# Last stage of a graph network: inverse root by reciprocal, square root and a Newton step, with 16 units written out

### What does this kernel compute?

```python
x = _layernorm(x + L0_gnn(x, adj, ...))     # two graph layers, LSTMs over windows of 1 to 4 nodes
x = _layernorm(x + L1_gnn(x, adj, ...))
# L0_gnn: h = relu(adj @ (h W + b)) twice, then for p in 1..4 the last hidden state of an LSTM replaces rows
# L1_gnn, on 128 graphs x 128 nodes x 128 features:
agg = einsum('nm,bmd->bnd', A_hat, x)
h   = relu(batchnorm(agg.reshape(-1, d) @ W1.T + b1))    # 256 features
out = batchnorm(h @ W2.T + b2)                            # z2 below is this product
# _layernorm(x) = (x - mean) / sqrt(var + 1e-5) along the 128 features
```

### What does the change do?

Variance + eps goes through a reciprocal on VectorE, a square root on ScalarE and four small operations of a Newton step on GpSimd, in place of the power on GpSimd. The product with the negated mean stays there. Each set has its own semaphore for "normalized", and TensorE and the scalings wait for their own set. The 16 units are written out without loops, in an order fixed for each engine by a list: `s` statistics of a set, `v` the row terms of a unit, `z` a scaling, `r` a root, `t` the Newton step and the shift, `n` normalized rows of a set; the number is 4t + u, `a` and `b` are the sets. ScalarE makes 6 of the 32 scalings (one of them half a set, the other half by VectorE) and GpSimd 26; ScalarE normalizes 24 sets and VectorE 8. A small square root stands on ScalarE ahead of the stage.

```diff
+
+END_ORDER = {
+    "DVE":
+    ("s0a s0b v0 s1a s1b v1 s2a s2b s3a v2 s3b s4a s4b s5a v3 v4 s5b v5 n3b s6a s6b v6 n5b s7a s7b "
+     "s8a s8b v7 v8 s9a s9b n7b s10a v9 s10b s11a v10 s11b n9b v11 s12a s12b s13a v12 s13b n11b s14a "
+     "s14b v13 s15a s15b v14 v15 n13b n14b n15b "),
+    "ACT":
+    ("z0a z3a z1a z2a z4a r0 z5a n0a r1 n0b n1a r2 n1b r4 r3 n2a n2b r5 n3a n4a n4b r6 n5a r7 n6a r8 "
+     "n6b n7a n8b r9 n8a r10 r11 n9a n10a n10b r12 n11a r13 n12a n12b r14 n13a r15 n14a n15a "),
+    "POOL":
+    ("z1b z0b z2b z3b z4b t0 z6a z6b t1 z7b z5b z8a t2 z8b t3 z9a z7a t4 t5 z10b z9b z10a t6 z12a "
+     "z11b t7 z12b t8 z11a z14a z13b t9 z13a t10 z15a t11 z14b z15b t12 t13 t14 t15 "),
+}
+
+
+def end_steps(engine):
+
+    for word in END_ORDER[engine].split():
+        unit = int(word[1:].rstrip("ab"))
+        yield word[0], unit // 4, unit % 4, "ab".index(word[-1]) if word[-1] in "ab" else None
+
...
-        y_norm = [sem(f"y_normed{u}") for u in range(4)]
-        y_second = {u: sem(f"y_second_set_normed{u}") for u in BY_VECTOR}
-        y_last = sem("y_last_normed")
-        y_here = sem("y_normed_by_vector")
+        y_stats = [sem(f"y_stats{u}") for u in range(4)]
+        y_veps = [sem(f"y_veps{u}") for u in range(4)]
+        y_inverse = [sem(f"y_inverse{u}") for u in range(4)]
+        y_root = [sem(f"y_root{u}") for u in range(4)]
+        y_norm = [[sem(f"y_normed{n}{u}") for u in range(4)] for n in range(2)]
         y_half = sem("first_graphs_scaled")
         y_out = sem("y_stored")
-        y_shift = [sem(f"y_shift{u}") for u in range(4)]
+        y_shift = [sem(f"y_newton_step{u}") for u in range(4)]
...
         def scale_z2(eng, n, t, u):
-
-            eng.wait_ge(y_full[u], 2 * t + 1)
-            eng.tensor_scalar(scaled[u][:, n, :],
-                              z[:, bass.ds(8 * t + (2 * u + n), 1), 0, :].rearrange("p o n -> p (o n)"),
-                              small[:, 1:2], small[:, 2:3], ALU.mult, ALU.add).then_inc(y_scaled[n][u], 1)
+            if t:
+                eng.wait_ge(y_full[u], 2 * (t - 1) + n + 1)
+            eng.tensor_scalar(scaled[u][:, n, :], z[:, 8 * t + 2 * u + n, 0, :], small[:, 1:2], small[:, 2:3],
+                              ALU.mult, ALU.add).then_inc(y_scaled[n][u], 1)
 
...
-            for u in range(4):
-                scale_z2(pool, 1, 0, u)
-
-            def row_powers(t, u, at=slice(0, GB), seen=0):
-
-                first_twice = 1 if u == 0 and not seen and not (isinstance(t, int) and t == 0) else 0
-                done = t + 1 + first_twice + seen
-                pool.wait_ge(y_mom[u], 2 * done)
-                nc.gpsimd.tensor_tensor(rstd[u][:, at], veps[u][:, at], neg_half[:, at], ALU.pow).then_inc(y_rstd[u], 1)
-                pool.wait_ge(y_rstd[u], done)
-                row_shift(u, at).then_inc(y_shift[u], 1)
-
-            row_powers(0, 0, slice(0, 4))
-            row_powers(0, 0, slice(4, 8), 1)
-            for u in range(1, 4):
-                row_powers(0, u)
-            scale_z2(pool, 1, 1, 3)
-            for t in range(1, LAST + 1):
-                for u in range(4):
-                    if t < LAST and u > 0:
-                        pool.wait_ge(y_mom[u], 2 * (t + 1))
-                        scale_z2(pool, 1, t + 1, u)
-                    row_powers(t, u)
+
+            def newton_and_shift(t, u):
+
+                pool.wait_ge(y_root[u], t + 1)
+                nc.gpsimd.tensor_tensor(mean_rstd[u], rstd[u], rstd[u], ALU.mult).then_inc(y_shift[u], 1)
+                pool.wait_ge(y_shift[u], 5 * t + 1)
+                nc.gpsimd.tensor_tensor(inverse[u], mean_rstd[u], veps[u], ALU.mult).then_inc(y_shift[u], 1)
+                pool.wait_ge(y_shift[u], 5 * t + 2)
+                nc.gpsimd.tensor_scalar(mean_rstd[u], inverse[u], -0.5, 1.5, ALU.mult, ALU.add).then_inc(y_shift[u], 1)
+                pool.wait_ge(y_shift[u], 5 * t + 3)
+                nc.gpsimd.tensor_tensor(rstd[u], mean_rstd[u], rstd[u], ALU.mult).then_inc(y_shift[u], 1)
+                pool.wait_ge(y_shift[u], 5 * t + 4)
+                row_shift(u, slice(0, GB)).then_inc(y_shift[u], 1)
+
+            for kind, t, u, n in end_steps("POOL"):
+                if kind == "z":
+                    scale_z2(pool, n, t, u)
+                else:
+                    newton_and_shift(t, u)
...
             def rows_out(t, u, x1_there=()):
-                pe.wait_ge(y_norm[u], t + 1)
-                if u in BY_VECTOR:
-                    pe.wait_ge(y_second[u], t + 1)
                 for n in range(2):
                     to = row_bank[u][n]
-                    if isinstance(t, int) and (t, u, n) == (0, 0, 0):
+                    if t:
+                        pe.wait_ge(y_norm[n][u], t)
+                    if (t, u, n) == (0, 0, 0):
                         pe.wait_ge(y_half, 1)
                     else:
                         pe.wait_ge(y_scaled[n][u], t + 1)
                     for b in range(4):
-                        if isinstance(t, int) and (t, u, n, b) == (0, 0, 0, 2):
+                        if (t, u, n, b) == (0, 0, 0, 2):
                             pe.wait_ge(y_scaled[0][0], 1)
...
-            with pe.Fori(1, HALVES // 4) as t:
+            for t in range(1, LAST + 1):
                 for u in range(4):
                     rows_out(t, u)
 
@@ -1110,51 +1116,27 @@
             with act.Fori(1, CHUNKS // TURN) as c:
                 relus(c)
 
-            def normed_rows(t, u, sets=range(2)):
-                for n in sets:
+            activation(small[:, 4:5], small[:, 4:5], ACT.Sqrt)
+
+            act.wait_ge(sem_bn2, 3)
+            for kind, t, u, n in end_steps("ACT"):
+                if kind == "z":
+                    if t:
+                        act.wait_ge(y_full[u], 2 * (t - 1) + n + 1)
+                    at = slice(BANK // 2 if (t, u, n) == (0, 0, 0) else 0, BANK)
+                    activation(scaled[u][:, n, at], z[:, 8 * t + 2 * u + n, 0, at], ACT.Identity, bias=small[:, 2:3],
+                               scale=small[:, 1:2]).then_inc(y_scaled[n][u], 1)
+                elif kind == "r":
+                    act.wait_ge(y_inverse[u], t + 1)
+                    activation(rstd[u], inverse[u], ACT.Sqrt).then_inc(y_root[u], 1)
+                else:
+                    act.wait_ge(y_shift[u], 5 * t + 5)
                     for b in range(4):
-                        at = z[:, bass.ds(8 * t + (2 * u + n), 1), 1, b * P:(b + 1) * P]
-                        ins = activation(at.rearrange("p o n -> p (o n)"), row_bank[u][n][:, b * P:(b + 1) * P],
-                                         ACT.Identity, bias=mean_rstd[u][:, 4 * n + b:4 * n + b + 1],
+                        ins = activation(z[:, 8 * t + 2 * u + n, 1, b * P:(b + 1) * P],
+                                         row_bank[u][n][:, b * P:(b + 1) * P], ACT.Identity,
+                                         bias=mean_rstd[u][:, 4 * n + b:4 * n + b + 1],
                                          scale=rstd[u][:, 4 * n + b:4 * n + b + 1])
-                return ins
-
-
-            def sets_here(u):
-                return range(1) if u in BY_VECTOR else range(2)
-
-            act.wait_ge(sem_bn2, 3)
-            def scale_here(n, t, u):
-                act.wait_ge(y_full[u], 2 * t + 1)
-                activation(scaled[u][:, n, :], z[:, 8 * t + 2 * u + n, 0, :], ACT.Identity, bias=small[:, 2:3],
-                           scale=small[:, 1:2]).then_inc(y_scaled[n][u], 1)
-
-
-            act.wait_ge(y_full[0], 1)
-            activation(scaled[0][:, 0, BANK // 2:BANK], z[:, 0, 0, BANK // 2:BANK], ACT.Identity, bias=small[:, 2:3],
-                       scale=small[:, 1:2]).then_inc(y_scaled[0][0], 1)
-            for n, t, u in ((0, 0, 1), (0, 0, 2), (0, 0, 3), (0, 1, 0), (1, 1, 0), (0, 1, 1)):
-                scale_here(n, t, u)
-            for n in range(2):
-                act.wait_ge(y_shift[0], n + 1)
-                ins = normed_rows(0, 0, (n,))
-            ins.then_inc(y_norm[0], 1)
-            scale_here(1, 1, 1)
-            scale_here(0, 1, 2)
-            for u in range(1, 4):
-                act.wait_ge(y_shift[u], 1)
-                normed_rows(0, u, sets_here(u)).then_inc(y_norm[u], 1)
-            with act.Fori(1, LAST) as t:
-                for u in range(4):
-                    act.wait_ge(y_shift[u], t + 1 + (u == 0))
-                    normed_rows(t, u, sets_here(u)).then_inc(y_norm[u], 1)
-                    if u == 1:
-                        act.wait_ge(y_full[0], 2 * t + 3)
-                        activation(scaled[0][:, 1, :], z[:, bass.ds(8 * t + 9, 1), 0, :].rearrange("p o n -> p (o n)"),
-                                   ACT.Identity, bias=small[:, 2:3], scale=small[:, 1:2]).then_inc(y_scaled[1][0], 1)
-            for u in range(4):
-                act.wait_ge(y_shift[u], LAST + 1 + (u == 0))
```

(103 more changed lines are left out.)

### What did one profiled run look like?

The page is one execution under the profiler, slowest core; times in us unless marked ns, Lnnn a source line. Parts: engine busy times, 40 slices in busy tenths (PEclk is TensorE's granted clock), DMA queues, the critical chain, the costliest instruction groups (busy, mean ns, idle before and its releaser), DMA issues.

```text
span 786.7 us, 15588 instructions
## 1 busy us (share of the span) xinstructions
PE 752.9 (96%) x5092; PEld 525.2 (67%) x5092; DVE 714.9 (91%) x1619; ACT 609.6 (77%) x1201; POOL 106.4 (14%) x113
## 2 busy tenths in 40 slices
PE   8999999999999999999999999999999898999873
PEld 6677777777677767777777777767776475444552
DVE  5888989899999999999999999999999999788997
ACT  4778687878787877787878778787878785699587
POOL 0000100000000000000000000000000100178586
PEclk9999999999999999999999999999999999999988
DMA  5000010100101010101010101010000010045355
GB/s 205 27 28 28 0 56 27 49 34 28 55 29 55 27 53 27 53 27 53 27 53 27 53 27 53 27 55 27 27 28 28 1 55 27 33 161 182 107 188 214
DMA packets 17694, 44.46 MB, mean 57 GB/s; under 512 B 2032, under 2 KB 3184, under 8 KB 17520
## 3 DMA queue, kind: packets, MB, share of 16 engines
q1 hardware_dynamic: 17504, 43.81, 15.6%
q10 hardware_dynamic: 144, 0.07, 0.0%
HBM read 27.09 MB, written 16.78 MB: 56 GB/s over the span
## 4 chain that ended last, share of the span: by engine, by line
PE 81%; DVE 10%; DMA 3%; POOL 2%; ACT 2%; issue 1%; SPq 1%; DVEq 0%; ACTq 0%; POOLq 0%
PE gate_bank L867 15%; PE gate_bank L868 15%; PE gate_bank L882 6%; PE gate_bank L892 6%; PE gate_bank L944 5%; PE front_bank L771 3%; PE front_bank L788 3%; PE front_bank L782 3%; PE gate_bank L875 3%; PE front_bank L776 3%; PE gate_bank L851 2%; PE gate_bank L853 2%; PE gate_bank L852 2%; DMA rows_sb<-in_x 2%; PE back_bank L831 2%; PE back_bank L833 2%
## 5 line engine op out<-in xcount | busy, mean ns | idle before, releaser
L867 PE MATMUL gate_bank<-h_hi,w_hi 128*128 128x256 f16 (+2 forms) x528 | 162.0, 307 | 3.0 <-ACT gate_o L1039 1.3
L868 PE MATMUL gate_bank<-h_hi,w_lo 128*128 128x256 f16 (+2 forms) x528 | 161.7, 306 | 0.0
L1039 ACT ACTIVATE gate_i<-gate_bank,lstm_bias 128x512 f32<-128x512 f32 (+2 forms) x176 | 100.1, 569 | 35.8 <-PE gate_bank L892 22.4
L1039 ACT ACTIVATE gate_o<-gate_bank,lstm_bias 128x512 f32<-128x512 f32 (+2 forms) x176 | 99.8, 568 | 22.3 <-PE gate_bank L892 17.5
L882 PE MATMUL gate_bank<-h_lo,w_hi 128*128 128x256 f16 (+2 forms) x384 | 115.8, 301 | 0.0
L867 PE MATMUL gate_bank<-s_hi,w_hi 128*128 128x256 f16 (+2 forms) x384 | 112.6, 302 | 2.4 <-DVE s_hi L1340 2.2
L868 PE MATMUL gate_bank<-s_hi,w_lo 128*128 128x256 f16 (+2 forms) x384 | 112.5, 301 | 0.0
L657 POOL TENSOR_TENSOR rstd<-veps,neg_half 128x8 f32<-128x8 f32 x15 | 28.2, 1883 | 621.3 <-DVE veps L1268 621.3
L1045 ACT ACTIVATE gate_f<-cell 128x512 f32<-128x512 f32 (+2 forms) x176 | 89.6, 511 | 26.2 <-DVE cell L1323 13.7
L1326 DVE SCALAR_TENSOR_TENSOR gate_f<-gate_o,gate_f 128x512 f32<-128x512 f32 (+2 forms) x176 | 94.0, 538 | 13.6 <-ACT gate_f L1045 12.5
L1039 ACT ACTIVATE gate_g<-gate_bank,lstm_bias 128x512 f32<-128x512 f32 (+2 forms) x176 | 99.8, 567 | 3.5 <-PE gate_bank L853 2.4
(11 more groups left out here) (271 smaller groups left out, 1785.6 us busy)
## 6 DMA issues: line engine op xcount, KB each, us to landing
x_kept<-normed_parts SPq DMA_DIRECT2D x16, 512.0 KB, 2.6
z<-x_kept SPq DMA_DIRECT2D x16, 512.0 KB, 3.7
rows_sb<-in_x SPq DMA_DIRECT2D x15, 512.0 KB, 3.3
x_front<-in_x SPq DMA_DIRECT2D x15, 512.0 KB, 4.7
out<-z SPq DMA_DIRECT2D x15, 512.0 KB, 3.1
z<-in_wr SPq DMA_DIRECT2D x1, 1536.0 KB, 6.9
x_front<-in_x SPq DMA_DIRECT2D x2, 256.0 KB, 3.4
out<-z SPq DMA_DIRECT2D x2, 256.0 KB, 2.2
```

The costliest lines, as they stand in the source:

```text
L867: mm(dst, w[0], v[0], start=start, stop=False)
L868: mm(dst, w[1], v[0], start=False, stop=False)
L1039: ins = activation(acts[gate][h][:, 0:n], gate_bank[h][bank_of(job, gate)][:, 0:n], ACT.Tanh if gate == "g" else ACT.Sigmoid, bias=lstm_bi ...
```

### How long did it take before?

| | before |
|---|---|
| median of 3 runs | 788.37 us |
| profiled execution, its own time | 788.49 us |
| its span in the profile | 786.7 us |
| mean granted TensorE clock (1 is 2.4 GHz) | 0.992 |
| busy in the span: TensorE, VectorE, ScalarE, GpSimd | 96%, 91%, 77%, 14% |
| busy of the 20 us from 740 to 760: the same four | 14.98, 18.98, 17.98, 17.53 us |
| granted clock 740 to 760, 760 to 775, 775 to 787 | 0.91, 0.89, 0.72 |
| first scaling of the last stage starts | 735.8 us |

### What was predicted before the run?

Idle gaps, no single engine, were to bound the last stage: ScalarE's 42.5 us from 735.8, 2 us of gaps and 3.1 us to the span's end give 783.4, 3.3 less. Predicted time 785.1 us, range 781.5 to 788.8.

### Did it help?

Change in run time: +0.19%.

| | before | after |
|---|---|---|
| median of 20 runs | 788.22 us | 789.50 us |
| lowest to highest | 787.61 to 788.99 | 787.92 to 792.32 |
| ratio after / before | | 1.0019, 95% interval 1.0012 to 1.0025 |
| profiled execution, its own time | 788.49 | 789.80 |
| span | 786.7 | 787.8 |

The changed kernel is 1.3 to 1.5 us slower. It also scatters over 4.4 us where the kernel before scatters over 1.4.

The account below looks back on a forecast made before the run.

Parts of the forecast that it names:

- three sums of work: Last stage: GpSimd about 41 us, VectorE about 40, ScalarE about 42.5, all under 47 us.
- 2 us of gaps: ScalarE in the last stage: idle time added to its 42.5 us of work from 735.8.
- the sizes of the work: Last stage: GpSimd about 1.3 us a unit and 0.78 a scaling; ScalarE's roots an estimated 0.25 us each.
- gaps set the end: Last stage: all three engine sums lie under 47 us, so idle gaps, not a full engine, set the end.
- 3.1 us behind its last rows: End of the last stage: time from the end of the last set of rows (783.6) to the span's end.
- an order that keeps units further apart closes gaps: Last stage: the new order, freeing banks by set, should close many gaps of 0.4 to 1.3 us.
- The forecast's own case for a slower kernel: Last stage: late roots stall ScalarE and GpSimd, 16 stalls of 0.3 to 0.4 us, about 791 us; chance slower 0.15.

### Why was the prediction wrong?

The forecast was 785.1 us, 3.3 less than before, from three sums of work and 2 us of gaps. The measured time is 789.5 us, above the range's 788.8, and the direction was wrong: the ratio is 1.0019 (1.0012 to 1.0025).

**The main cause.** The order written down for VectorE puts the row terms of several units (variance + eps, the negated mean and the reciprocal that the root needs) behind statistics or normalized rows of other units. ScalarE takes its list in order and has the square root of a later unit ahead of rows that are ready. It stood 8.1 us ahead of roots, up to 1.8 us at a time. With the row terms moved behind their own statistics, and not one operation added or taken away, the kernel took 786.03 us, 0.9976 of the kernel before (0.9967 to 0.9985) and 3.4 us less than the changed kernel, and those waits fell to 2.2 us. The forecast was missed by 4.4 us, and the move alone gives 3.4 of them back. Part of that comes with a fuller clock, which the moved order has in most executions (0.995 or more in 9 of 11, against 2 of 20): between executions at the same mean granted clock the difference is 2.0 us at 0.996 (medians 786.0 and 788.0) and 1.3 at 0.993 (788.0 and 789.3).

**Right: the sizes of the work.** GpSimd's four small products and the shift take 1.33 us a unit (forecast 1.3), a scaling 0.77 (forecast 0.78), and its sum is 40.9 us (forecast 41). VectorE is busy 39.5 us in the last stage (forecast 40), and ScalarE 40.2, less than the forecast 42.5, since a root next to other work takes some 0.1 us of ScalarE's time from its start to the next start, not 0.25.

**Right: that gaps set the end.** All three sums lie below the length of the stage (the forecast set them against 47 us from the first scaling to the last set of rows; the times it read, 735.8 and 783.6, give 47.8), and no engine is full over all of it. GpSimd came nearest: from 750.0 to 773.1 nothing stood between its operations but the waits for its own results.

**Wrong: the step "2 us of gaps".** The forecast added 42.5 us of work on ScalarE, 2 us of gaps and 3.1 us behind its last rows. Measured in the profiled execution are 40.2, 9.2 and 3.4 us, so the gaps alone are 7.2 us over. The forecast held that an order that keeps units further apart closes gaps. It was a guess, made without following one unit through the three lists. The gaps on ScalarE came to 9.2 us, against 6.7 in the kernel before. Its work went down, from 41.1 to 40.2 us, and its gaps went up, and the time from the first rows of unit 4 to those of unit 12 was 22.8 us in both kernels. The lists in the diff were enough to find it: between `s13b` and `v13` on VectorE stand `n11b s14a s14b`, 1.27 + 1.33 us in the chain of waits, and on ScalarE `r13` stands ahead of `n12a`.

**Where the loss lies.** With the pace equal, the changed kernel is behind ahead of unit 4 and ahead at the end. From the first scaling to the first rows of unit 4 it took 19.3 us against 16.0 before, and from the first rows of unit 12 to the end of the span 10.8 against 12.2. In the first of these stretches lie two of the waits ahead of roots, 1.7 and 1.5 us, and the low clock told below. With the row terms moved it took 17.4 us, and the pace fell to 20.2. The kernel before also makes the row terms of unit 0 by set, the changed one by unit: its first rows come 5.1 us behind the first scaling, those of the changed kernel 6.7, and 6.0 with the row terms moved and a full clock.

**The forecast's own case for a slower kernel was near the mechanism, not its form.** It named a fixed order that stalls ScalarE and GpSimd on late roots, behind five dependent steps, and priced it at 16 stalls of 0.3 to 0.4 us, 4.8 to 6.4 in all, and a time of 791 us. In the profiled execution there were five, the first at 740 and then four between 748 and 777, of 1.4 to 1.8 us, 8.1 in all, and they came from the place of the row terms in VectorE's list. The time was 789.5 us. This case was given a chance of 0.15.

**What the formula and the order are worth.** With the power put back into the new order the kernel took 792.31 us (1.0062) and GpSimd was busy 24.37 of 25 us from 748 to 773. With the new formula alone, in the order of the kernel before and each root one unit ahead, it took 792.15 us (1.0059); there ScalarE waited 9.2 us for reciprocals and VectorE was busy 24.09 of the same 25 us. Each half by itself cost more than both together. In these kernels the cheap formula was of use where GpSimd was full, and 26 scalings on GpSimd cost more without it.

**GpSimd was not the first limit, as far as the runs part the two.** With 3.0 us of its scalings taken away (part of the output is then not computed) the changed kernel came down by 0.9 us, within the overlap of the intervals, and its pace did not change; with the row terms moved as well, the same cut brought 1.7 us (786.03 to 784.33) and a pace of 18.9 in place of 20.2. The two limits are not cleanly parted: the chain of waits of the changed kernel runs through GpSimd from 750.0 to 764.8, and through VectorE's work ahead of a late reciprocal from 765.9 to 769.2 and from 772.0 to 776.9, and that execution with less scaling had a clock of 0.83 from 750 to 760, where the changed kernel had 1.00.

**The clock.** In the profiled execution of the changed kernel TensorE's granted clock was 0.50, its lower level of 1.2 GHz, from 738 to 740, behind a gap of 1.8 us on TensorE; in that before it was 1.00 there, behind a gap of the same length, and fell later, to 0.50 from 758 to 762. So this gap alone does not decide it. It adds to the scatter: among the 20 runs, the two with the highest mean clock, 0.996, took 787.9 and 788.0 us, and the three with the lowest, 0.988 to 0.991, 791.2 to 792.3. Even those two fastest are only level with the kernel before (788.2). With eight products added on TensorE just ahead of the stage, one execution had a full clock from 732 to 770 and still took 52.4 us for the stage, against 50.9, of which the products' own delay is at most 1.0. So the low clock is not what kept the 3.3 us from coming; how much of the 1.3 us it adds was not settled.

**What stays open.** Roots moved later on ScalarE, in place of row terms moved earlier on VectorE, were not tried. Earlier row terms also let GpSimd start a unit earlier, and the fuller clock came with them, so the 3.4 us are the worth of early row terms as a whole. How much of it is ScalarE's waits alone was not parted.

### What carries over to other kernels?

When a fixed order by engine is replaced by another, add up the work of each engine, but then follow one item through all the lists: an operation that waits for another engine stands in front of everything behind it in its own list, and its input must not be produced behind unrelated work. A step moved to a third engine was cheap here only when it was fed at once; a short operation that feeds others goes directly behind what it needs. When a cost is taken away and the time stays, look which wait ends last before the cost is called harmless: here GpSimd's work counted fully only after the late row terms were gone.

### What did the runs show of the hardware?

VectorE's short operations on SBUF can be held up by GpSimd. In the kernel after, a negated mean of 128 x 8 elements, which takes 0.16 us just before:

```profile
748.67 0.16 DVE L1341 TENSOR_SCALAR gate_i<-gate_i 128x8 f32<-128x8 f32 x1
748.71 0.80 POOL L549 TENSOR_SCALAR mixed<-z,small 128x512 f32<-128x512 f32 x1
...
748.93 0.59 DVE L1341 TENSOR_SCALAR minus_mean<-bn 128x8 f32<-128x8 f32 x1
```

It ends at 749.52, with GpSimd's scaling at 749.51. The same happened at 759.24 (0.59 us, end at 759.83, GpSimd's scaling at 759.80) and, with variance + eps, at 772.70 (0.39 us, end at 773.09, the scaling at 773.07). The reciprocal started at 748.78, beside the same scaling, took 0.20 us and was not held, and neither was the negated mean at 759.90 (0.17 us), beside a scaling on GpSimd from 759.79 to 760.55; what decides it no run here shows. The Trainium skill, "GPSIMD Engine Reference", section "Specifications", says that GpSimd shares its SBUF interfaces with VectorE and that they contend where a VectorE instruction runs in a two-port performance mode or has two inputs in SBUF. The trace agrees in that VectorE's scalings and some of these short operations are slowed beside GpSimd's; which mode they ran in no run here shows. Of two scalings of 128 x 512 that overlapped, the later one was the longer: GpSimd's took 0.98 us and VectorE's 0.54 when VectorE's began 0.19 us earlier (kernel before), and VectorE's 0.99 and GpSimd's 0.78 when GpSimd's began 0.06 us earlier (new formula in the old order).

The table switch for the square root cost nothing here: the load took 1.28 us and stood in a wait of ScalarE ahead of the stage, and no other load followed between roots and scalings.

```profile
725.74 1.28 ACT L1119 ACT_TABLE_LOAD   x1
727.03 0.20 ACT L1119 ACTIVATE small<-small 128x1 f32<-128x1 f32 x1
734.92 0.60 ACT L1127 ACTIVATE mixed<-z,small 128x256 f32<-128x256 f32 x1 [7.68 <-DVE small L1464]
```

The Trainium skill, "ScalarE: Activation LUTs", section "What ACT_TABLE_LOAD costs", gives about 1283 ns for the load, and the trace agrees.
